# A graph network kernel: adds split around the last but one cell, and the second normalisation in groups behind the cells of the last step

### Which function is being tuned?

```python
edge_index = stack([src, dst])                      # 50000 edges, sorted by dst; 3125 nodes of 128 features
h = maximum(layernorm(x), 0)
for _ in range(4):                                  # steps
    trans = einsum('nd,tod->tno', h, W_edge) + b_edge[:, None, :]   # 4 edge types
    a = segment_sum(trans[etypes, src], dst)
    gi, gh = a @ W_ih.T + b_ih, h @ W_hh.T + b_hh   # GRU cell, three gates each
    r, z = sigmoid(ir + hr), sigmoid(iz + hz)
    n = tanh(inn + r * hn)
    h = (1 - z) * n + z * h
x = x + h
h = maximum(layernorm(x), 0)                        # the second normalisation
hw = einsum('nf,hfo->nho', h, W)                    # 4 heads of 32
e = leaky_relu(e_src[src] + e_tgt[dst]) * edge_weight   # scores are hw times a
att = segment_softmax(e, dst)
out = x + segment_sum(hw[src] * att, dst)
```

### What does the change do?

In every step, in span 17, the adds are split: those of the first seven edge tiles come first, then unit 11's table rows and the products of unit 12 with its old state (`gru_h`), and then the other six adds. The closing of the last strip is evicted by ScalarE behind unit 11's work, and the rest of unit 12's cell (`gru_x`) follows in turn 18.

In the last step, the second normalisation is no longer done at the end for all tiles. `LN_AT` names the units that are normalised behind the cell of each turn: 7 tiles in turn 13, 6 in 14, 6 in 15, 2 in 16 and 4 (units 11 and 12) in turn 18. Each group takes its own mean, variance, square root and reciprocal; its tiles pass through a small buffer (`fresh`), and through two PSUM banks for the transposes and two for the products instead of four and two. The first 21 tiles of `tab_h` are written by one DMA instead of two.

```diff
--- before.py
+++ after.py
@@ -336,6 +336,7 @@
         blank_words = wide[:, n_base + size((NT * 3, P), bf16):n_base + size((NT * 3, P), bf16) + BANK // 2 * (NT // 2 + 1)]
         blank = blank_words.bitcast(bf16).rearrange("p (c n) -> p c n", n=BANK)
         rec = sb("rec", [P, 2, HEADS])
+        fresh = cut(wide, 0, (n_base // P, P))
 
         ps = ctx.enter_context(nc.psum_tensor("ps", [P, 8, BANK], fp32))
         acc = ps[:, :, :].rearrange("p b c -> p (b c)")
@@ -403,12 +404,23 @@
         FIRST = {5: [0], 6: [5], 7: [6], 9: [1], 10: [2, 7], 11: [8], 13: [3], 14: [4], 15: [9], 16: [10], 17: [11], 18: [12]}
         LATER = {2: [0], 6: [5], 7: [6], 8: [1], 9: [2], 10: [7], 11: [8], 13: [3], 14: [4], 15: [9], 16: [10], 17: [11], 18: [12]}
 
+        LN_AT = {13: [0, 5, 6, 1], 14: [2, 7, 3], 15: [8, 4, 9], 16: [10], 18: [11, 12]}
+
         def units_at(s, j):
 
             return (FIRST if s == 0 else LATER).get(j, [])
 
         turn_of = [{u: i for i, u in enumerate(itertools.chain(*(units_at(s, j) for j in range(GH + 1))))} for s in range(STEPS)]
         chunk_unit = [next(u for u, (a, b) in enumerate(UNITS) if a <= P * t < b) for t in range(NT)]
+        ln_units = list(itertools.chain(*(LN_AT.get(j, []) for j in range(GH + 1))))
+        ln_tiles = [t for u in ln_units for t in range(UNITS[u][0] // P, -(-UNITS[u][1] // P))]
+        assert sorted(ln_tiles) == list(range(NT)) and sorted(ln_tiles[0:NT - 4]) == list(range(NT - 4))
+        ln_at = {u: sum(-(-UNITS[w][1] // P) - UNITS[w][0] // P for w in ln_units[0:i]) for i, u in enumerate(ln_units)}
+
+        def ln_span(u):
+
+            return range(ln_at[u], ln_at[u] + -(-UNITS[u][1] // P) - UNITS[u][0] // P)
+
         tile_seq = [[t for u in turn_of[s] for t in range(UNITS[u][0] // P, -(-UNITS[u][1] // P))] for s in range(STEPS)]
 
         LATE_PIECES = ([(ND - 1 - b, p) for ps_, bs_ in (((2, 1), (0, 1)), ((0,), (0, 1)), ((3,), (0, 1)), ((4,), (0, 1)))
@@ -648,7 +660,7 @@
                              zeros[0:PITCH, 0:(LOOKQ + 1 - tail) * 3 * HEADS]).then_inc(s_fz, 16)
                 for j in range(2):
                     sp.dma_start(seq_i[:, j, :], dst_seq[:, j, :]).then_inc(s_fseq[j], 16)
-                for t0, t1 in ((0, NT // 2), (NT // 2, NT - 4), (NT - 4, NT - 1)):
+                for t0, t1 in ((0, NT - 4), (NT - 4, NT - 1)):
                     sp.wait_ge(s_lf, t1)
                     sp.dma_start(tab_h[P * t0:P * t1, :].rearrange("(t p) d -> p t d", p=P), hrow[:, t0:t1, :]).then_inc(s_lw, 16)
                 sp.wait_ge(s_lf, NT)
@@ -765,7 +777,7 @@
                             pool.indirect_dma_start(g_msg[:, n % RINGS * HALF + k - k0, :], None, tabs[s % 2],
                                                     bass.IndirectOffsetOnAxis(idx0[:, k:k + 1], 0)
                                                     ).then_inc(s_garr[n % RINGS * 2 + (k - k0) // QT], 16)
-                pool.wait_ge(s_lw, 64)
+                pool.wait_ge(s_lw, 48)
                 for j, (k0, k1) in enumerate(SPANS):
                     if j >= RINGS:
                         pool.wait_ge(s_fdone, j - RINGS + 1)
@@ -845,15 +857,8 @@
                     act.activation(nrm[0:r, t, :], ps[0:r, t % 2, 0:D], ACT.Copy)
                     act.activation(scores[0:r, t, :], ps[0:r, t % 2, D:D + 2 * HEADS], ACT.Copy).then_inc(s_lf, 1)
 
-                def rows_fast(t):
-                    act.wait_ge(s_lp, t + 1)
-                    r = ROWS[t]
-                    act.activation(hrow[0:r, t, :], ps[0:r, t % 2, 0:ROW], ACT.Copy)
-                    act.activation(et_s[0:r, HEADS * t:HEADS * (t + 1)], ps[0:r, t % 2, ROW:ROW + HEADS], ACT.Copy).then_inc(s_lf, 1)
-
                 if rounds == 1:
                     sum_steps()
-                    norm(1, rows_fast)
                     return attend()
                 steps(nc.scalar, step)
                 norm(1, rows_out)
@@ -904,6 +909,11 @@
                     act.activation(gate[:, i, 0:n], ps[:, 5, UNIT * i:UNIT * i + n], ACT.Sigmoid, bias=bgh[:, i:i + 1]).then_inc(s_sg, 1)
                 act.wait_ge(s_np, v + 1)
                 act.activation(pre[:, 0:n], pre[:, 0:n], ACT.Tanh, bias=bih_s[:, 2:3]).then_inc(s_th, 1)
+
+            def strip_evicted(s, i):
+                act.wait_ge(s_gcl, s * GS + i + 1)
+                n = GSTRIPS[i][1] - GSTRIPS[i][0]
+                act.activation(agg_g[:, i % 2, 0:n], ps[:, 1 + i % 2, 0:n], ACT.Copy).then_inc(s_gev, 1)
 
             def next_table(s, u):
                 if s == STEPS - 1:
@@ -925,6 +935,29 @@
                     act.dma_start(tabs[(s + 1) % 2][TYPES * P * t:TYPES * (P * t + ROWS[t]), :].rearrange("(p k) d -> p (k d)", k=TYPES),
                                   tabst[0:ROWS[t], slot, :]).then_inc(s_tw[slot], 16)
 
+            def rows_fast(i):
+                t = ln_tiles[i]
+                r = ROWS[t]
+                bank = 7 * (i % 2)
+                act.wait_ge(s_lp, i + 1)
+                act.activation(hrow[0:r, t, :], ps[0:r, bank, 0:ROW], ACT.Copy)
+                act.activation(et_s[0:r, HEADS * t:HEADS * (t + 1)], ps[0:r, bank, ROW:ROW + HEADS], ACT.Copy).then_inc(s_lf, 1)
+
+            def norm_units(us, group):
+                act.wait_ge(s_var, group + 2)
+                for u in us:
+                    t0, t1 = UNITS[u][0] // P, -(-UNITS[u][1] // P)
+                    last = act.activation(rstd[:, t0:t1], mv[:, t0:t1, 1], ACT.Sqrt, bias=eps[:, 0:1])
+                last.then_inc(s_sd, 1)
+                order_ = [i for u in us for i in ln_span(u)]
+                for i in order_:
+                    t = ln_tiles[i]
+                    act.wait_ge(s_nt, NT + i + 1)
+                    act.activation(h_t[:, P * t:P * t + ROWS[t]], ps[:, 3 + i % 2, 0:ROWS[t]], ACT.Relu).then_inc(s_relu, 1)
+                    if i > order_[0]:
+                        rows_fast(i - 1)
+                rows_fast(order_[-1])
+
             def sum_steps():
                 for t in range(0, NT, 4):
                     t1 = min(NT, t + 4)
@@ -939,15 +972,17 @@
                         for u in units_at(s, j)[0:1]:
                             gates(s, u)
                         moved_out(s, j, 1)
-                        for i in shuts_in(j) if j < GH else ():
-                            act.wait_ge(s_gcl, s * GS + i + 1)
-                            n = GSTRIPS[i][1] - GSTRIPS[i][0]
-                            act.activation(agg_g[:, i % 2, 0:n], ps[:, 1 + i % 2, 0:n], ACT.Copy).then_inc(s_gev, 1)
+                        for i in shuts_in(j) if j < GH - 1 else ():
+                            strip_evicted(s, i)
                         for u in units_at(s, j)[0:1]:
                             next_table(s, u)
                         for u in units_at(s, j)[1:]:
                             gates(s, u)
                             next_table(s, u)
+                        if s == STEPS - 1 and j in LN_AT:
+                            norm_units(LN_AT[j], sorted(LN_AT).index(j))
+                        for i in shuts_in(j) if j == GH - 1 else ():
+                            strip_evicted(s, i)
 
             def hot_turned(j):
                 k0, k1 = SPANS[j]
@@ -1100,10 +1135,11 @@
                     mm(ps[0:ROWS[t], t % 2, 0:D + 2 * HEADS], h_t[:, P * t:P * t + ROWS[t]], w1_s[:],
                        start=True, stop=True).then_inc(s_lp, 1)
 
+                if rounds == 1:
+                    pe.wait_ge(s_lf, NT)
+                    return attend()
                 norm(1, layer_rows)
                 pe.wait_ge(s_lf, NT)
-                if rounds == 1:
-                    return attend()
 
                 def turn(n, h):
 
@@ -1295,11 +1331,11 @@
                         if moved_at[y] == g:
                             move(y)
 
-            def add_rows_of(s, j):
+            def add_rows_of(s, j, a=0, b=HALF):
                 k0, k1 = GSPANS[j]
                 n = s * GH + j
                 pe.wait_ge(s_ghot, n + 1)
-                for k in range(k0, k1):
+                for k in range(k0 + a, min(k0 + b, k1)):
                     if (k - k0) % QT == 0:
                         pe.wait_ge(s_garr[n % RINGS * 2 + (k - k0) // QT], landed(n, (k - k0) // QT))
                     if k in opens_at:
@@ -1316,7 +1352,11 @@
                     if k in shut_at:
                         shut_bank(1 + shut_at[k] % 2).then_inc(s_gcl, 1)
 
-            def gru(s, u):
+            def places_of(n):
+
+                return [ps[:, 5, 0:n], ps[:, 5, UNIT:UNIT + n], ps[:, 6, 0:n], ps[:, 6, UNIT:UNIT + n]]
+
+            def gru_h(s, u):
                 a, b = UNITS[u]
                 n = b - a
                 v = s * NU + turn_of[s][u]
@@ -1324,11 +1364,15 @@
                     pe.wait_ge(s_left, v)
                     pe.wait_ge(s_tbe, min(STEPS - 1, s) * NT + (
                         0 if s == STEPS - 1 else sum(-(-UNITS[w][1] // P) - UNITS[w][0] // P for w in list(turn_of[s])[0:turn_of[s][u]])))
```

(72 more changed lines are left out.)

### What did one profiled run look like?

One profiled execution on the slowest core, in us unless ns is written; L12 is line 12 of the kernel. 1 busy time (PEld: TensorE's weight loads), 2 busy tenths in 40 slices (PEclk: granted clock), 3 DMA queues, 4 the chain that ended last, 5 costly groups with the idle time before them and its releaser, 6 DMA issues.

```text
span 2177.1 us, 23262 instructions
## 1 busy us (share of the span) xinstructions
PE 1636.3 (75%) x9012; PEld 1115.9 (51%) x9135; DVE 676.1 (31%) x1782; ACT 233.1 (11%) x551; POOL 1518.3 (70%) x1549
## 2 busy tenths in 40 slices
PE   6313999899899997899998799996662566555565
PEld 3211554556555665555565555665541565445454
DVE  7668120123310332301232310112232333443443
ACT  3000000001100111100010100000031111111110
POOL 0777777777477777477777747777727777777772
PEclk9555999899988998889998889987665556665656
DMA  5995443355455654356564346541214222222221
GB/s 191 392 356 185 148 148 126 116 156 170 142 155 170 189 177 118 95 162 184 168 186 124 115 137 186 157 139 52 52 49 82 57 56 58 61 61 58 63 58 31
DMA packets 112164, 290.26 MB, mean 133 GB/s; under 512 B 36678, under 2 KB 48670, under 8 KB 109616
## 3 DMA queue, kind: packets, MB, share of 16 engines
q1 hardware_dynamic: 49728, 147.57, 21.4%
q0 software_dynamic: 49120, 92.36, 16.4%
q10 hardware_dynamic: 13200, 48.76, 5.7%
HBM read 229.95 MB, written 58.62 MB: 133 GB/s over the span
## 4 chain that ended last, share of the span: by engine, by line
POOL 67%; issue 21%; PE 7%; DVE 2%; DMA 2%; another core or an unknown queue 0%; ACT 0%; POOLq 0%; DVEq 0%; ACTq 0%
POOL wide L765 45%; POOL wide L774 16%; POOL tab_a L746 6%; PE ps L1466 1%; PE ps L1016 1%; PE ps L1288 1%; PE ps L1352 1%; PE ps L1458 1%; DMA wide<-tab_h,src_i 0%; PE ps L1100 0%; PE ps L1312 0%; PE ps L1000 0%; DMA wide<-tab,idx 0%; PE ps L1017 0%
## 5 line engine op out<-in xcount | busy, mean ns | idle before, releaser
L1288 PE MATMUL ps<-wide 128*128 128x512 bf16 (+1 forms) x2618 | 652.1, 389 | 43.4 <-DMA wide<-tab_a 37.7
L765 POOL DMA_INDIRECT wide<-tab0b,idx x502 | 487.9, 972 | 195.5 <-issue 152.4
L765 POOL DMA_INDIRECT wide<-tab,idx x502 | 490.8, 978 | 176.6 <-issue 152.4
L774 POOL DMA_INDIRECT wide<-tab_h,src_i x391 | 392.6, 1004 | 156.6 <-issue 117.9
L1312 PE MATMUL ps<-wide 128*128 128x64 f32 (+7 forms) x2288 | 344.3, 313 | 198.8 <-DMA wide<-tab,idx 87.1
L1312 PEld LDWEIGHTS ps<-wide 128*128 128x128 f32 x2288 | 338.5, 231 | 221.2 <-DMA wide<-tab0b,idx 68.4
L1288 PEld LDWEIGHTS ps<-wide 128*128 128x128 bf16 (+1 forms) x2700 | 265.9, 100 | 359.3 <-issue 86.3
L746 POOL DMA_INDIRECT tab_a<-wide x140 | 141.2, 1009 | 42.7 <-issue 42.7
L1804 DVE TENSOR_TENSOR wide<-iota,rel_s 128x896 f32<-128x896 f32 x72 | 77.7, 1081 | 233.2 <-PE ps L1312 233.2
L1466 PE MATMUL ps<-wide 128*128 128x64 f32 (+7 forms) x866 | 131.5, 321 | 0.0
L1911 DVE TENSOR_TENSOR wide<-ps,be_s 128x512 f32<-128x512 f32 (+1 forms) x75 | 51.8, 691 | 256.6 <-PE ps L1352 256.6
(11 more groups left out here) (217 smaller groups left out, 1262.3 us busy)
## 6 DMA issues: line engine op xcount, KB each, us to landing
wide<-tab_a SPq DMA_DIRECT2D x180, 640.0 KB
tab_a<-wide ACTq DMA_DIRECT2D x9, 1664.0 KB, 41.3
tab_a<-wide ACTq DMA_DIRECT2D x9, 1536.0 KB, 45.6
tab0b<-wide ACTq DMA_DIRECT2D x48, 256.0 KB, 2.4
setup<-tab_k SPq DMA_DIRECT2D x20, 576.0 KB, 9.0
wide<-tab,idx POOLq DMA_INDIRECT x502
wide<-tab0b,idx POOLq DMA_INDIRECT x502
wide<-tab_h,src_i POOLq DMA_INDIRECT x391, 2.6
```

What stands on the lines that cost most here:

```text
L765: pool.indirect_dma_start(g_msg[:, n % RINGS * HALF + k - k0, :], None, tabs[s % 2], bass.IndirectOffsetOnAxis(idx0[:, k:k + 1], 0)).then_ ...
L774: pool.indirect_dma_start(edge[:, slot, :], None, tab_h, bass.IndirectOffsetOnAxis(src_i[:, k:k + 1], 0)).then_inc(s_farr[j % RINGS * 2 + ...
L1288: last = mm(ps[:, bank, :], hs[s % 2][0:rows, c, v, :], ring[0:rows, q % AR, i, :], start=(g == begun_at[x] and v == 0), stop=(g == done_a ...
```

### How long did it take before?

| | before |
| --- | --- |
| median of 3 runs | 2176.35 us (2175.19 to 2185.02) |
| the profiled execution's own time | 2178.9 us |
| its span | 2177.1 us |
| busy: PE (TensorE) | 1636.3 us, 75% |
| busy: POOL (GpSimd) | 1518.3 us, 70% |
| busy: DVE (VectorE) | 676.1 us, 31% |
| busy: ACT (ScalarE) | 233.1 us, 11% |
| chain that ended last, share by engine | POOL 67%, issue 21%, PE 7%, DVE 2%, DMA 2% |
| indirect DMAs of the steps (L765) | 1004, about 0.97 us each |
| indirect DMAs of the attention (L774) | 391, 1.00 us each |
| granted TensorE clock, mean | 0.796 |

### What was expected?

The kernel was taken to be bound by GpSimd issuing gathers (15 in 18 us) and a serial chain without gathers at each step's end. 2176.4 - 9 (steps 0 to 2) - 13 (last step) + 2 (lateness) = 2156 us, range 2148 to 2166.

### Did it help?

The edit saved 0.85% of the run time.

The kernel with the change takes 2161.42 us, the median of 6 runs (2152.46 to 2166.63), against 2178.55 us for the kernel before beside it (6 runs, 2175.19 to 2185.02). The ratio is 0.9915, with a 95% interval of 0.9887 to 0.9942: faster by 0.85%. That is 17.1 us by the medians and 18.5 us by the ratio.

What follows compares the result with a forecast made beforehand.

Steps and rivals of the forecast that it cites:

- The groups: End of the last step: with four tiles left to normalise, the last table write goes out 12 us earlier.
- TensorE keeps up: Last step, beside the groups: it falls 8 to 10 us behind at clock 0.62, keeps up if granted 0.84.
- the 2 us set aside for lateness: Last step: 2 us added to the time for TensorE falling behind and starting the last adds late.
- The bad case: Last step: clock stays low, groups take 10 us each, last adds 25 us late, split gains nothing; about 2180 us.
- some 10 us busy: Last step: TensorE is busy some 10 us in a span of 17.5 us, before the groups' work is added.
- The table switches: Last step: the groups add ScalarE table switches of 1.28 us behind cells.
- The split in the last step: End of the last step: moving the hidden half of the last cell ahead gives 1 us more.
- Steps 1 and 2: Ends of these steps: products, transposes and hidden half moved ahead of the last six tiles' adds; net gain 3 us each.
- the adds 2.6 us late: Step ends: the gap of 5.3 us is too short for the moved work, so the last adds start 2.6 us late.
- Step 0: End of this step: the same move ahead of the last six tiles' adds, claimed to gain 3 us net.

Runs made afterwards that it cites:

- The repeat: The kernel with the change timed again without edits, beside the kernel before on the same chip: 2157.95 us, ratio 0.9896.

### Why was the prediction right, and which of its terms were not?

The forecast was 2156 us from 2176.4, a gain of 20 us: 3 us for the split of the adds at the end of each of steps 0 to 2, 13 us at the end of the last step (12 for the normalisation in groups, 1 for the split), and 2 us given back because TensorE would fall behind. The kernel took 2161.4 against 2178.6 us, 17 us less, and in a second set of runs 2158.0 against 2180.1, 22 us less. The mechanism was right at the ends of steps 1, 2 and 3. That the sum fits as well as it does is in part luck, since one term had the wrong sign and the time that came back did so elsewhere.

**The main cause: the gathers pause for less time at the ends of the steps.** GpSimd's gathers set the time (62% of the chain that ended last), and their rate did not change. The four pauses between them were 21.9, 24.4, 23.8 and 37.1 us, 107.2 in all, and are 24.1, 19.0, 19.0 and 22.1, 84.2 in all. The repeat gave 84.9. About two thirds of it, 15 us, is at the end of the last step.

**The groups: 12 us forecast, 11.7 measured.** The argument was that 21 of 25 normalised tiles leave the chain behind the last cell, which would bring the last write of the table 12 us forward. From the aggregation to that write it took 17.8 us before and 6.0 us after, 11.8 less. With the groups alone, without the split, the last pause was 25.4 instead of 37.1 us. With all 25 tiles moved back to the end in the new form, and everything else kept, the kernel took 18.5 us more (2176.4 against 2158.0 us), and the last pause was 40.9 us. So the place of the tiles pays, not their form. The form by itself is dearer: with all tiles at the end its last pause was 7.0 us longer than that of the old form (40.9 against 33.9 us, both with the split), among other things for 2.54 us of square roots, one per unit, where one of 0.32 us stood.

**TensorE keeps up, as forecast, and it pays less for it than it seems.** The question was whether it would fall behind the gathers in the turns with 6 or 7 tiles more, at a granted clock of 0.62. In the last 87.5 us up to the step's last gather, the products of 21 tiles add 21.8 us of durations, yet TensorE's busy time rose only from 57.7 to 61.7 us. Its granted clock was 0.68 instead of 0.62, and the work that was there before got shorter, from 62.8 to 50.0 us of durations: the hidden halves of the cells (the products with the old state) took 9.9 instead of 14.6 us of it, the adds 27.7 instead of 30.5 us. The rest is overlap, since durations of neighbouring products overlap and busy time counts that once. Its waits for gathers fell from 28.4 to 15.9 us and took up the rest. GpSimd issued as many gathers as before, and the last adds began 3.4 us after the last gather was issued, against 2.8 us. So of the 2 us set aside for lateness 0.6 came.

The bad case (groups of 10 us each beside their cells, adds 25 us late, 2180 us in all) took the lower clock level for all of this. The six products of a hidden half took 2.93 us in these turns before, which is that level; behind the groups they took 1.46 to 1.71 us in three of the cells and 2.35 in the fourth. The forecast's "some 10 us busy" in a span was also the low end: the five spans of the kernel before had 10.2 to 13.7 us.

**The table switches cost nothing on the chain.** The activation table is loaded behind a group or a cell while ScalarE has nothing to do, 1.28 us each, and the first square root of the last group follows the aggregation without one (its load, at 1589.99, ends 2.1 us before). After each of the eight loads in the turns with groups ScalarE still waits 0.5 us or more for another engine. The Trainium skill, "ScalarE: Activation LUTs", section "What ACT_TABLE_LOAD costs", gives about 1283 ns for the load and 2.66 us with the drain. The trace has the 1.28 us; no drain stands ahead of a load in these rows (the activation before it ends at 1589.98), and one behind it could not be told from the wait.

**The split in the last step: 1 us forecast, 2.2 to 3.2 measured.** With the split alone the last pause was 33.9 instead of 37.1 us; 2.2 us of this lie up to the aggregation, where the split acts. Between the adds and the last cell's products with the sums it took 3.6 instead of 6.3 us, since two transposes, a step of VectorE and the hidden half (2.29 us) no longer stand there. In the last step unit 11 has no table products, so the adds were only 0.1 to 0.6 us late. The forecast gives no working for its 1 us.

**Steps 1 and 2: 6 us forecast, 5.7 to 10.2 measured**, in five executions with the split (by 5.4 and 4.8 us, 3.8 and 5.4, 3.6 and 2.1, 2.8 and 5.0, 3.9 and 3.9 under the 24.4 and 23.8 us of before). The mechanism was as described: the moved work leaves the chain behind the adds, but the gap ahead of them is too short for it, so the adds start late. The first part is the same in all ten cases: from the start of the last adds to the last cell's products with the sums it took 2.8 us, where it had taken 8.9 and 8.6. The second part is the one that varies. The forecast had the adds 2.6 us late, from products priced at the lower clock level (3.5 us for unit 11's table rows, which took 1.98 us in all ten). They began 3.3 to 6.5 us after the last gather was issued, against 2.9 and 2.8 before, so 0.4 to 3.7 us late. They no longer start when their gather lands but when the chain through unit 11's cell is done, and that chain runs on TensorE at whichever level the clock has. At the two ends of the range, in step 2, the six products of unit 11's hidden half took 1.56 us and the adds began 3.6 us after the gather, or 2.93 us and 6.5 us; 1.4 us of the difference are those products, and the rest arose in the adds and products before them.

**Step 0: 3 us forecast as a gain, 2.2 us measured as a loss.** This is the step of the argument that failed. The forecast took 3 us for each of three steps from the rows of step 1 alone. There is no gap to fill in step 0. In the 18 us up to the last gather, TensorE of the kernel before was busy for 17.1 us there and for 13.7 us at the end of step 1, where it then waited 5.3 us for the last adds' gather; in step 0 that wait was 0.5 us. It reaches the adds of the first seven edge tiles only 1.5 to 1.9 us after the last gather is issued. The adds of the other six, which used to cover the computation of unit 11's cell, are put behind it, and TensorE waits 1.59 and 1.06 us in between. With the split left out in step 0 alone, that pause was 22.1 instead of 24.1 us (21.9 before the change); this is one execution, and its rows show the adds back in their place, 3.9 us after the last gather and not 9.1.

**About 3 us come back at the very end, and were not forecast.** The 2 us that the forecast gave back were for adds that start late, not for this. From the last gather to the end the kernel took 37.5 us before, 37.2 with the split alone, and 40.6 to 40.9 in all five executions with the new form of the normalisation. The last 38 adds of the attention took 5.26 us, and now take 8.37, in a stretch of 10 us in which the granted clock is 0.50 and not 0.67. That part of the program was not touched. That the clock takes the 3 us is shown by those rows; why it is at its lower level there in all five, and in neither of the two executions with the old form, is open, and no run was spent on it. So 23 us of pauses bring about 20, which is close to the forecast's 20 because the terms that were too small (steps 1 and 2, the split in the last step) and the errors the other way (step 0, the end) nearly cancel.

The spread of the change's own runs (2152.5 to 2166.6 us) is wider than the effect of any of its smaller parts. The pauses do not explain it as far as it was traced: they were 84.2 us in the first trace of the change and 84.9 in the second, while everything but the pauses was 2066.3 and 2073.2 us. What makes those stretches longer is open.

### What carries over to other kernels?

When one engine issues at a fixed rate and the others only have to keep up, count the pauses in its stream before anything else: each microsecond taken out of the chain that holds one is a microsecond of the kernel, unless another part gives it back as the end did here, and work put into the time in which it runs is free as long as the others have waits there. Compare engines' busy times between stretches that hold the same work, counted back from the same event, since a changed kernel is elsewhere at the same microsecond. Move work ahead of a wait only where that wait is in the trace: the same reordering gained 2 to 5 us at the ends of two steps and lost 2 us at the end of the one in which the engine was late anyway. And after such a move the start hangs on the moved chain, no longer on the data, so it inherits that chain's spread.

### What did the runs show of the hardware that was not expected?

- The same six products took 2.93 us in one execution and 1.56 us in another at the same place of the same program part, and 38 products 8.37 or 5.26 us. The Trainium skill, "TensorE: Matmul & The Clock Gate", section "What's actually happening", has a clock of two levels that follows how busy the engine has been. The rows agree with two levels: 4 us around those six products were granted 0.51 and 1.00. No run here shows what decides at this place.
- Work added to TensorE in its waits cost less than its own time: 21.8 us of products raised the busy time in a stretch of 87.5 us by 4.0 us. The granted clock was 0.68 there instead of 0.62, and the other products got shorter, from 62.8 to 50.0 us. The repeat of the change (59.2 us busy, clock 0.70) and the groups alone (61.6 us, 0.68) show the same.
- A gather of 128 rows landed 2.8 to 3.1 us after its issue at the end of the last step in the three traces without a write beside it, and 4.4 us after it in one of the four in which a write of 1386 KB had gone out 5.2 to 5.7 us before. The Trainium skill, "DMA: Bandwidth & Descriptors", section "Queues, rings and completion order", says that each DMA engine takes turns between its queues a packet at a time. That a large write slows a small read beside it would fit that, but these traces do not decide it: the DMA engines were busy for 0.66 to 0.75 of the 10 us around it in all four, against 0.15 with the split alone, and in the other three the gather had landed after 3.1 to 3.4 us at most.
